# A fused image-text block: token transposes ahead of a bias product, and a shorter chain that splits the row maxima

**Trace summary.** How to read it: one execution, slowest core, us unless ns; L and a number is a source line. 1 busy time by engine, 2 the same in 40 slices (tenths; PEclk the granted TensorE clock), 3 DMA queues, 4 the chain that set the end, 5 groups by cost and what they waited for, 6 DMA issues and landing times.

```text
span 1226.7 us, 19327 instructions
## 1 busy us (share of the span) xinstructions
PE 1097.7 (89%) x7731; PEld 809.0 (66%) x7731; DVE 679.3 (55%) x1890; ACT 394.5 (32%) x901; POOL 45.5 (4%) x81
## 2 busy tenths in 40 slices
PE   4898797888799999899989998999899989888895
PEld 3443464555486678568857875777588657676795
DVE  1378666564744666557654765476547643623432
ACT  1222132223324333443334333432343234223221
POOL 4200000100000000000000000000000000000000
PEclk8999899999989899989999998999899999788998
DMA  9100061422052014203320332042204220040000
GB/s 262 50 1 0 20 176 29 74 60 38 16 116 46 9 40 101 46 9 59 82 46 9 71 69 45 10 87 53 46 9 87 53 46 2 10 87 2 2 9 9
DMA packets 39441, 60.80 MB, mean 50 GB/s; under 512 B 6660, under 2 KB 31224, under 8 KB 38776
## 3 DMA queue, kind: packets, MB, share of 16 engines
q1 hardware_dynamic: 36256, 56.84, 21.5%
q10 hardware_dynamic: 3096, 2.74, 0.9%
HBM read 42.77 MB, written 16.34 MB: 48 GB/s over the span
## 4 chain that ended last, share of the span: by engine, by line
PE 63%; DVE 16%; ACT 4%; issue 2%; DMA 1%; SPq 1%; POOL 0%; DVEq 0%; POOLq 0%
PE PS L696 15%; PE PS L674 12%; DVE mx L1368 7%; PE PS L795 6%; PE PS L889 5%; PE PS L830 5%; PE PS L803 4%; PE PS L836 3%; PE PS L898 2%; PE PS L845 1%; DMA qst<-mrows 1%; PE PS L927 1%; PE PS L770 1%; PE PS L1019 1%; DVE acc L724 1%
## 5 line engine op out<-in xcount | busy, mean ns | idle before, releaser
L696 PE MATMUL PS<-w,hid 128*128 128x192 f32 x1152 | 231.1, 339 | 2.5 <-DVE acc L724 1.9
L709 ACT ACTIVATE hid<-PS,b 128x370 f32<-128x370 f32 x192 | 109.2, 569 | 316.7 <-PE PS L674 315.1
L696 PEld LDWEIGHTS PS<-w,hid 128*128 128x128 f32 x1152 | 197.8, 197 | 13.2 <-issue 5.1
L1368 DVE TENSOR_REDUCE mx<-PS 128x2 f32<-128x356 f32 x288 | 127.4, 519 | 131.7 <-PE PS L830 99.0
L1107 ACT ACTIVATE probs<-PS 128x356 f32<-128x356 f32 x288 | 110.9, 486 | 22.3 <-PE PS L830 12.8
L674 PE MATMUL PS<-x2T_hi,w_hi 128*128 128x370 f32 x192 | 91.9, 479 | 0.0
L845 PE MATMUL PS<-masks,ident_bf 128*128 128x256 bf16 (+1 forms) x288 | 73.4, 256 | 0.0
L889 PE MATMUL PS<-probs,va 128*17 128x178 f32 x1536 | 67.3, 315 | 6.4 <-ACT probs L1107 6.4
L795 PE MATMUL PS<-xT,w_at 96*96 96x370 f32 x192 | 68.2, 500 | 2.6 <-ACT xT L1067 1.7
L830 PE MATMUL PS<-kst,qst 96*128 96x178 bf16 x384 | 64.7, 264 | 6.3 <-issue 2.2
L770 PE MATMUL PS<-masks,ident_bf 128*128 128x356 bf16 x351 | 62.4, 327 | 4.0 <-POOL hid L1693 4.0
(11 more groups left out here) (232 smaller groups left out, 1727.3 us busy)
## 6 DMA issues: line engine op xcount, KB each, us to landing
qst<-scr_q SPq DMA_DIRECT2D x96, 144.0 KB, 4.6
scr_q<-qs SPq DMA_DIRECT2D x16, 432.0 KB, 3.3
scr_k<-ks SPq DMA_DIRECT2D x16, 432.0 KB, 4.1
kst<-scr_k SPq DMA_DIRECT2D x16, 432.0 KB, 5.0
kst<-scr_k SPq DMA_DIRECT2D x16, 288.0 KB, 5.9
cols<-in_x_cols SPq DMA_DIRECT2D x6, 392.0 KB, 12.7
w<-in_w SPq DMA_DIRECT2D x1, 2304.0 KB, 29.4
kst<-scr_k SPq DMA_DIRECT2D x16, 144.0 KB, 6.3
```

Source lines behind the costliest of these rows:

```text
L696: ins = nc.tensor.matmul(tile_psum((6, 7), i), hid[u % 2][:, 128 * i:128 * i + 128], w2[:, u, :], start=(j == 0 and i != 1), stop=(j == FT ...
L709: nc.scalar.activation(hid[u % 2][:, 0:XN], PS[:, 4 + u % 2, 0:XN], ACT.Relu, bias=b1[:, u:u + 1]).then_inc(S["h_ready"], 1)
L1368: nc.vector.tensor_reduce(out, PS[:, g, 0:T2].rearrange("p (b j) -> p b j", b=2), AX.X, ALU.max)\
```

**Starting point.**

- time, median of 3 runs: 1234.02 us (1228.44 to 1234.77)
- profiled execution: time: 1228.34 us
- profiled execution: span: 1226.7 us
- mean granted TensorE clock: 0.947
- TensorE (PE) busy: 1097.7 us, 89%
- VectorE (DVE) busy: 679.3 us, 55%
- ScalarE (ACT) busy: 394.5 us, 32%
- chain that ended last, on PE / DVE / ACT: 63% / 16% / 4% of the span

**Reference program.**

```python
h = concatenate([tok(x), txt], axis=1)              # 16 x 178 x 192
h = h + attn1(_layernorm(h))                        # 12 heads, softmax over the keys
# second block, on n = _layernorm(h):
logits = gamma * _zscore_last(logits, T)            # second attention, 12 heads
probs = softmax(logits)
x = _layernorm(src + attn @ Wo.T + bo, ln1_g, ln1_b)
gate_scores = softmax(x @ Wg.T + bg)
combine = top 2 of E = 4 gate scores, the others 0
hid = relu(einsum('btd,edf->ebtf', x, W1) + b1)
y = einsum('ebtf,efd->ebtd', hid, W2) + b2          # b2: the bias product
ff = einsum('ebtd,bte->btd', y, combine)
h = h + _layernorm(x + ff, ln2_g, ln2_b)
```

**Change tried.** At the end of a round the transposes of `x2_wide` come before the last expert step (the bias product) instead of behind it; the order of VectorE and ScalarE stays. The split of the maxima takes six operations instead of nine, three of them links of the chain instead of eight: the negation is folded into the first cast and the first subtraction, and the third part is written as the remainder itself, without a cast to bf16 of its own.

```diff
-CHAIN_STEPS = {... "dve_max0": 8, "dve_max1": 8,
+CHAIN_STEPS = {... "dve_max0": 3, "dve_max1": 3,
...
-            def rest(self):
-                self.steps(MOE_STEPS)
+            def rest(self, but=0):
+                self.steps(MOE_STEPS - but - self.done)
...
                 pe_key(pe, 0, nxt)
-            moe.rest()
+            moe.rest(1)
             if b is not None:

                 pe.wait_ge(S["x2_ready"], at(b, 1, 1))
...
                         ins = nc.tensor.transpose(PS[:, (2, 3)[h], 128 * i:128 * i + 128],
                                                   x2_wide[:, i, 128 * h:128 * h + 128], ident[:])
                 ins.then_inc(S["x2T_psum"], 1)
+            moe.rest()
             if nxt is not None:
                 pe_value(pe, 0, nxt)
...
             dve.wait_ge(S["s_used", s], at(r, 3 * HH, 3 * HH))
-            ch.link(nc.vector.tensor_scalar(mneg[:], mx[:], -1.0, None, ALU.mult))
-            for c in range(3):
-                ch.link(nc.vector.tensor_copy(mbf[:], mneg[:]))
-                ins = nc.vector.tensor_copy(mpart[:, :, c, :], mbf[:])
-                if c < 2:
-                    ch.link(ins)
-                    ch.link(nc.vector.tensor_tensor(mneg[:], mneg[:], mbf[:], ALU.subtract))
-            ins.then_inc(S["m_split", s], 1)
+            ch.link(nc.vector.tensor_scalar(mbf[:], mx[:], -1.0, None, ALU.mult))
+            nc.vector.tensor_copy(mpart[:, :, 0, :], mbf[:])
+            ch.link(nc.vector.scalar_tensor_tensor(out=mneg[:], in0=mx[:], scalar=-1.0, in1=mbf[:],
+                                                   op0=ALU.mult, op1=ALU.subtract))
+            ch.link(nc.vector.tensor_copy(mbf[:], mneg[:]))
+            nc.vector.tensor_copy(mpart[:, :, 1, :], mbf[:])
+            nc.vector.tensor_tensor(mpart[:, :, 2, :], mneg[:], mbf[:], ALU.subtract).then_inc(S["m_split", s], 1)
             ch.end()
```

More of the change, by code:

```diff
@@ L84 @@
 PROB_UNITS = 4
-CHAIN_STEPS = {"dve_tok": 15, "dve_front0": 19, "dve_front1": 10, "dve_norm1": 13, "dve_split": 9, "dve_max0": 8, "dve_max1": 8,
+CHAIN_STEPS = {"dve_tok": 15, "dve_front0": 19, "dve_front1": 10, "dve_norm1": 13, "dve_split": 9, "dve_max0": 3, "dve_max1": 3,
                "dve_out0": 1, "dve_out1": 1, "dve_x2": 27, "dve_moe": 16, "act_deviation": 2}
```

**After the run.** Faster: a run takes 1.5% less time than it did.

| | before | after | ratio (95% interval) |
|---|---|---|---|
| first set: median | 1231.23 us | 1213.64 us (1208.64 to 1215.65) | 0.985 (0.9804 to 0.9895) |
| second set: median | 1230.58 us | 1214.37 us (1210.73 to 1220.07) | 0.9885 (0.9842 to 0.9928) |
| span of the first profile | 1226.7 us | 1212.2 us | |
| mean granted clock of that profile | 0.947 | 0.953 | |
| TensorE busy | 1097.7 us | 1094.6 us | |

The change is 14 to 18 us faster by these ratios, 1.2 to 1.5%; 1221.0 was forecast, with 1214.0 as the lower end. In the two traces TensorE has the same 7731 products and is busy 3.1 us less; the other 11.4 us that the span lost are time between them.

What follows compares the result with a forecast made beforehand. TensorE was taken to set the pace, 89% busy. Gains of 5.6, 5.4 and 0.7 us summed to 11.7 off 1234.0, or 1222.3; as the profiled execution took 1228.3, 1221.0 us was forecast, range 1214.0 to 1229.0.

Steps and rivals of the forecast that it cites:

- The round's end: End of a round: transposes fit into TensorE's 1.16 us wait, VectorE keeps up; 0.8 us in each of seven rounds, 5.6 us.
- The split: Maxima split, nine operations to six: about 0.67 us or somewhat more each, 5.4 us over the first attention's eight passes.
- The second attention: Split there: two expert steps on TensorE cover the chain; only 0.7 us counted, for the last of them.
- The clock: Strongest slower rival: TensorE's mean grant falls from 0.947 to 0.927, costing 16 us, time 1238; slower overall 0.04.

**Why the prediction was too cautious.**

The forecast was 1221.0 us, 1214.0 at the lowest; 1213.64 was measured, and 1214.37 in a second set. The direction and both mechanisms were right. Two steps failed: the wait that the shorter split takes away was counted too small (6.1 us; 8.3 went), and the clock stood only on the side of the risks, with nothing for the faster side.

**Main cause.** Two waits of TensorE went. The transposes now run in the time in which TensorE waits for VectorE's last expert sums, and VectorE splits the maxima in 1.07 us instead of 1.98. Before the bias product the wait fell from 9.3 to 4.8 us, before the transposes of the maxima from 8.6 to 0.3. On TensorE's path that is 0.78 us in each of seven rounds, 5.5 us, and 8.3 us: 13.8 us. With TensorE's clock at full level in both kernels, held there by dummy products in the second attention's maximum pass, the change took a steady round (the four in the middle of the launch run the same program) from 119.1 to 116.65 us. As wholes these two kernels took 1226.26 and 1214.27 us, 12 us apart, though the changed one had the lower mean grant (0.957 against 0.964).

That 13.8 us comes so near to the 14 to 18 measured is partly luck, because the clock takes back and gives on the way. In the first trace of the changed kernel the four steady rounds, from which about 6.8 us of waits went, gave 0.2 us; the last two rounds, at a higher clock, gave 8.2; and 2.4 us came ahead of all that was changed. How the gain divides between waits and clock is not shown. An estimate: over the 48 runs of the kernel before that were taken beside the experiments, a straight line gives 1.5 us less time for each 0.001 more of mean grant (correlation -0.91). By this line the grants of the two sets, 0.954 and 0.950 against 0.947, stand for about 11 and 4 us, and the waits for about 6 and 10. It is rough, as a higher grant is not worth the same everywhere: the kernel before with the dummies lies 22 us above the line.

**The round's end: right.** Forecast were 0.8 us a round and 5.6 us in all, from the transposes fitting into the wait and VectorE just keeping up. Measured were 0.78 us. With the transposes moved alone the kernel gained 6.0 us (ratio 0.9951, 0.9920 to 0.9982). That this is the wait alone is not shown: in the trace of that kernel the steady rounds kept only 0.1 to 0.3 us of the 0.8.

**The split: too small, the first step that failed.** The prediction said that six operations remain out of nine, "so about 0.67 us goes, somewhat more where an operation no longer waits for the one before", and summed 5.4 + 0.7 = 6.1 us; the wait shows 8.3. Three operations at 0.22 us are the 0.67; two of those that remain start 0.11 us after their predecessor instead of 0.22, because no link stands between them, which is another 0.22. So 0.91 us goes from each chain, and nearly all of the 8.6 us with it. The row of the wait had set the bound, and the chain had only to get as short as TensorE's expert steps beside it. With the measured terms the sum would have been 13.8 us instead of 11.7. From the 1231.23 us that the kernel before took beside the changed one, that is 1217.4; the 3.8 us from there to 1213.64 are not in any term, and the clock is the likely source. In time, the short chain alone gained 2.6 and 6.9 us in two sets of runs, so the whole 8.3 us did not come out by itself either.

**The second attention: right in the trace of before, for a reason that was not seen.** The prediction said that two expert steps of TensorE cover the split chain there. They did, because they ran in large part at half the clock: 3.16 us for the steps in the kernel before, from 764.19 to 767.35, at a mean grant of 0.60 (windows: from:to, us, TensorE busy, granted clock, DMA share, GB/s):

```profile
764.19:767.35 3.16, 3.16 (x14) 0.60 0.00 0
```

In the changed kernel the half-level stretch reaches over the whole of the same steps, which then take 3.62 us:

```profile
756.67:760.29 3.62, 3.62 (x13) 0.50 0.02 5
```

From the first split's transposes to the second's a steady round took 26.73 us before and 27.21 after, so 0.5 us of what was gained ahead of it went here. With the clock held at full level in both kernels by the dummy products the same stretch took 26.48 and 25.60: there the short chain was worth another 0.88 us a round.

**The clock: counted on the slower side alone, the second step that failed.** The prediction priced a lower grant as its strongest rival. The grant did not fall; over the runs it was 0.954 and 0.950 against 0.947. It rose a little, by the line above worth 4 to 11 us, and the prediction had nothing for that. The clock also decides how much of the removed time is kept. In the first trace of the changed kernel the steady rounds took 118.5 and 120.4 us in turn, at grants of 0.97 and 0.96, and gave nothing in all (478.0 to 477.8 us for four); in the second trace they gave 5.0. The Trainium skill ("TensorE: Matmul & The Clock Gate", What's actually happening) says that the clock is at half by default and activity releases it, and that what watches the activity runs freely and is not tied to the kernel. The trace agrees so far: rounds with the same program lie at mean grants of 0.92 to 0.97 within one execution of the kernel with the short chain alone.

**That the two parts help each other through it is not shown.** With the short chain alone the kernel gained 2.6 and 6.9 us in two sets of runs (ratios 0.9979 and 0.9944), less than the 8.3 us of waits that went, and its first trace has half-level stretches behind the bias product in four of five rounds, up to 6 us dear (125.31 against 119.10 us). Multiplied with the 0.9951 of the transposes alone, the two ratios make 0.993 and 0.9895; the whole change measured 0.985 and 0.9885. With intervals of about 0.004 to either side that does not tell a mutual help from a plain sum. What is shown is that the clock can do it: with six dummy products in the wait before the bias product and nothing moved, no product starts earlier, and yet the short chain went from 0.9944 to 0.9887, level with the whole change at 0.9885, and the grant from 0.949 to 0.955. So a wait filled with work, useful or not, can be worth as much as the same wait cut from the path. That the moved transposes act through the clock in this way too is possible but only argued: the grant of the whole change beside these runs was 0.950, and its second trace also has one such stretch.

**What stays open.** How much of the 14 to 18 us is waits and how much is clock. Which rounds meet a half-level stretch behind the bias product differs from trace to trace, and each kernel has only one or two traces; the kernel with the change and dummy products in the maximum pass has three there. The 4 us between the two sets of the whole change lie within their intervals.

**What to carry to other kernels.**

Read the wait itself before counting the operations of the chain that ends it: the wait (8.6 us here) bounds what can go from the path, whatever the clock then does, and a chain of small operations shrinks by its links as well as by its count. Where an engine must wait anyway, put work there that is needed later; on TensorE, whose clock can fall, filling such a wait was worth some 7 us here even with dummy products. When a round gains less than the wait that went from it, compare rounds at the same granted clock before looking for a new wait.

**What the runs showed of the hardware.**

- A VectorE operation on 128 x 36 elements took 0.18 to 0.20 us; with a semaphore link between them two such operations start 0.22 us apart, without one 0.11 us. The link counts and not the need for the result: the old chain had one between the copy to `mpart` and the subtraction, which does not read `mpart`, and they started 0.22 us apart (770.66 to 770.88 in the kernel before with the dummies).
- What a half-level stretch of TensorE's clock costs depends on the work under it. Over the maximum pass, which VectorE paces, taking it away was worth 0.4 us a round in the kernel before; over the same place in the changed kernel, 1.6 us (27.21 to 25.60); behind the bias product, where TensorE has no waits, it cost up to 6 us.
- Within one kernel, unchanged, a run's time goes with its mean grant: the kernel before took 1220.07 us at 0.950 and 1235.48 us at 0.941, and over 48 of its runs the correlation is -0.91.
